# Two iterations of the routing in each of 24 blocks in place of three in each of 16, with the search behind them

### Which function is being tuned?

```python
EPS, N_ITERS, FETCH_K = (1.0, 50, 9.0 / 8.0)     # NQ, NKV = 256, 512; WIN = 128

def coor_descent(s, k):
    logk = jnp.log(jnp.asarray(k, s.dtype))
    def body(_, ab):
        a, b = ab
        a = EPS * (logk - jax.nn.logsumexp((s + b) / EPS, axis=-1, keepdims=True))
        b = -jax.nn.relu(s + a)
        return (a, b)
    a, b = jax.lax.fori_loop(0, N_ITERS, body, (jnp.zeros_like(s[..., :1]), -s))
    return jnp.exp((s + a + b) / EPS)
...
light_out = light_local_attn(x, gamma_light, wq_light, wkv_light, wo_light)
scores_q, idx_q = route(x, q_routing_token, NQ)        # route: coor_descent, then top_k
scores_kv, idx_kv = route(x, kv_routing_token, NKV)
routed_q = jnp.take_along_axis(x, idx_q[..., None], axis=1)
routed_kv = jnp.take_along_axis(x, idx_kv[..., None], axis=1)
routed_out = heavy_attn(routed_q, routed_kv, scores_kv, gamma_heavy, wq_heavy, wkv_heavy, wo_heavy)
routed_out = routed_out * scores_q[..., None]
heavy_out = jnp.zeros_like(x).at[jnp.arange(b)[:, None], idx_q].set(routed_out)
return light_out + heavy_out
```

### Which lines change?

`UP`, the number of turns of the loop over two chunks, goes from 2 to 3, and `PER`, the iterations in a block, from 3 to 2; the number ahead of the loop stays at 50 - 48 = 2. The third place for an iteration in a block, behind the second share of projections, is gone. The search keeps its 12 rounds, three a block, and moves from the fifth chunk to the seventh, with one chunk behind it. GpSimd copies the input of the eighth chunk before any scatter, and starts all 64 scatters after the search.

```diff
--- before.py
+++ after.py
@@ -1936,8 +1936,9 @@
         tok = r.sb("tok", [P, CT])
 
         rt = Descent(r, S)
-        UP = NC // 2
-        PER = 3
+        UP = NC - 1
+        PER, SEEK = 2, 3
+        REST = B * (NC - UP)
         AHEAD = ITERS - UP * B * CT * PER
         proj = [("x", h) for h in range(KD)] + [(n, j) for n in ("q", "k", "v") for j in range(CT)]
         SKIP = -(len(proj) + AHEAD) % 4
...
@@ -2103,11 +2104,8 @@
                     for kind, j in share[w][1]:
                         pe_unit(pe, u, 1 - s, kind, j)
                         u += 1
-                if descend:
-                    pe_sum(pe, u)
-                    u += 1
                 if select:
-                    pe_count(pe, u, PER * w + 2)
+                    pe_count(pe, u, SEEK * w + 2)
                     u += 1
             skip = -u % 4
             for _ in range(skip):
...
@@ -2161,17 +2159,12 @@
                 act.activation(y[:, w % 2], pu[:, u % 4, 0:D], ACT.Copy).then_inc(y_ready, 1)
                 act.drain().then_inc(free, 1)
                 u += 1
-                if descend:
-                    rt.act_exp(act)
                 if more:
                     for kind, j in share[w][1]:
                         act_unit(act, u, 1 - s, kind, j)
                         u += 1
-                if descend:
-                    act_log(act, u)
-                    u += 1
                 if select:
-                    act_count(act, u, PER * w + 2)
+                    act_count(act, u, SEEK * w + 2)
                     u += 1
             skip = -u % 4
             if skip:
@@ -2182,16 +2175,16 @@
                 if descend:
                     rt.dve_sum(dve)
                 if select:
-                    rt.dve_count(dve, c, PER * w)
+                    rt.dve_count(dve, c, SEEK * w)
                 if w < CT - 1 or nxt:
                     dve_max(dve, c, (w + 1) % CT)
-                for k in range(1, PER):
-                    if descend:
+                for k in range(1, SEEK):
+                    if descend and k < PER:
                         rt.dve_step(dve, c)
                         rt.dve_sum(dve)
                     if select:
-                        rt.dve_step_down(dve, c, PER * w + k - 1)
-                        rt.dve_count(dve, c, PER * w + k)
+                        rt.dve_step_down(dve, c, SEEK * w + k - 1)
+                        rt.dve_count(dve, c, SEEK * w + k)
                     if k == 1 and (w < CT - 1 or nxt):
                         dve_normalise(dve, c, (w + 1) % CT)
                 dve.wait_ge(y_ready, 1)
@@ -2205,7 +2198,7 @@
                 if descend:
                     rt.dve_step(dve, c)
                 if select:
-                    rt.dve_step_down(dve, c, PER * w + PER - 1)
+                    rt.dve_step_down(dve, c, SEEK * w + SEEK - 1)
 
         def dve_normalise(dve, c, w):
             dve.wait_ge(e_ready, 1)
@@ -2230,9 +2223,7 @@
                         for t in range(0, NT, CT):
                             pool.tensor_scalar(xn[:, t:t + CT, D + 2], tok[:], float(t * P), None, ALU.add)
                         pool.drain()
-                    if n == B * NC - 2:
-                        scatter_rows(pool, S, 0)
-                for n in (2, 1, 3):
+                for n in (0, 2, 1, 3):
                     scatter_rows(pool, S, n)
 
             @block.sync
@@ -2266,8 +2257,8 @@
                 with pe.Fori(0, UP) as _i:
                     pe_chunk(pe, 0, True, True, True)
                     pe_chunk(pe, 1, True, True, True)
-                for n in range(R4):
-                    pe_chunk(pe, n % 2, n < R4 - 1, n < R4 - 1, False, n == 0)
+                for n in range(REST):
+                    pe_chunk(pe, n % 2, n < REST - 1, n < REST - 1, False, n == 0)
 
             @block.scalar
             def _(act):
...
```

More of the change, by code:

```diff
@@ L2068, in pe_chunk @@
                 if select:
-                    pe_count(pe, u, PER * w + 0)
+                    pe_count(pe, u, SEEK * w + 0)
                     u += 1
@@ L2091, in pe_chunk @@
                 if select:
-                    pe_count(pe, u, PER * w + 1)
+                    pe_count(pe, u, SEEK * w + 1)
                     u += 1
@@ L2135, in act_chunk @@
                 if select:
-                    act_count(act, u, PER * w + 0)
+                    act_count(act, u, SEEK * w + 0)
                     u += 1
@@ L2154, in act_chunk @@
                 if select:
-                    act_count(act, u, PER * w + 1)
+                    act_count(act, u, SEEK * w + 1)
                     u += 1
@@ L2289, in _ @@
                 rt.act_scores(act)
-                for n in range(R4):
-                    act_chunk(act, n % 2, n < R4 - 1, n < R4 - 1, False, n == 0)
+                for n in range(REST):
+                    act_chunk(act, n % 2, n < REST - 1, n < REST - 1, False, n == 0)
             @block.vector
@@ L2306, in _ @@
                 rt.dve_scores(dve, c)
-                for n in range(R4):
-                    dve_chunk(dve, c, n % 2, UP + n // 2, n < R4 - 1, False, n == 0)
+                for n in range(REST):
+                    dve_chunk(dve, c, n % 2, UP + n // 2, n < REST - 1, False, n == 0)
 def phase_heavy(kit, S, early):
```

### Where does the old version spend its time?

The page is one execution under the profiler, slowest core; times in us unless marked ns, Lnnn a source line. Parts: engine busy times, 40 slices in busy tenths (PEclk is TensorE's granted clock), DMA queues, the critical chain, the costliest instruction groups (busy, mean ns, idle before and its releaser), DMA issues. The chain is left out here.

```text
span 2810.4 us, 47470 instructions
## 1 busy us (share of the span) xinstructions
PE 2295.2 (82%) x14317; PEld 1240.1 (44%) x14317; DVE 1683.8 (60%) x3710; ACT 1347.5 (48%) x2972; POOL 192.7 (7%) x339
## 2 busy tenths in 40 slices
PE   5669999875999774999999999999944477888878
PEld 2235556553666440343334433434333245555545
DVE  4788887613222445788877878878358344563323
ACT  2345654433222340467666666666722255555535
POOL 0111010000000001000000000000010000006300
PEclk7889999987999895799999999999977799999979
DMA  3000000010000023110101101000010000001000
GB/s 114 15 23 16 16 8 8 15 38 15 0 0 0 31 104 106 35 36 25 36 25 31 37 19 36 25 25 2 2 40 0 31 9 9 8 8 32 16 31 8
DMA packets 82298, 72.69 MB, mean 26 GB/s; under 512 B 21542, under 2 KB 79455, under 8 KB 82054
## 3 DMA queue, kind: packets, MB, share of 16 engines
q1 hardware_dynamic: 75142, 65.80, 7.6%
q0 software_dynamic: 3648, 2.15, 0.4%
q10 hardware_dynamic: 3264, 1.77, 0.3%
HBM read 50.05 MB, written 25.79 MB: 27 GB/s over the span
## 5 line engine op out<-in xcount | busy, mean ns | idle before, releaser
L1388 DVE TENSOR_REDUCE att_mx<-att_MX 128x1 f32<-128x512 f32 (+3 forms) x1280 | 704.5, 604 | 143.9 <-DVEq L1386 115.1
L1375 ACT ACTIVATE att_Pr<-att_ST 128x512 f32<-128x512 f32 (+3 forms) x1280 | 581.3, 542 | 303.2 <-ACTq L1374 288.9
L1257 PE MATMUL att_MX<-att_K,att_Q 48*128 48x512 bf16 (+3 forms) x1280 | 346.7, 362 | 78.4 <-PEq L1256 68.1
L1281 PE MATMUL att_ST<-att_Q,att_K 51*128 51x512 bf16 (+7 forms) x2560 | 338.8, 348 | 9.2 <-PEq L1279 7.7
L1301 PE MATMUL att_OV<-att_Pr,att_Vg 128*32 128x512 f32 (+3 forms) x2560 | 305.5, 550 | 0.1
L1257 PEld LDWEIGHTS att_MX<-att_K,att_Q 48*128 48x128 bf16 x1280 | 99.5, 94 | 392.7 <-issue 373.7
L1281 PEld LDWEIGHTS att_ST<-att_Q,att_K 51*128 51x128 bf16 (+1 forms) x2560 | 140.2, 94 | 92.9 <-issue 45.4
L500 PE MATMUL mix_pF<-mix_xm,cmw_Wfk 128*128 128x512 f32 x256 | 120.2, 621 | 20.8 <-ACT mix_kf L562 10.6
L926 PE MATMUL ffn_pF<-ffn_fT,ffn_w1T 128*128 128x512 f32 x256 | 118.2, 619 | 17.8 <-PEq L924 17.8
L518 PE MATMUL mix_pO<-cmw_Wfv,mix_kf 128*128 128x256 f32 x512 | 112.1, 380 | 2.5 <-ACT mix_sg L571 2.5
L965 DVE TENSOR_TENSOR ffn_o<-ffn_pO,ffn_b 128x256 f32<-128x256 f32 x32 | 13.6, 424 | 164.9 <-DVEq L964 164.9
(11 more groups left out here) (329 smaller groups left out, 3563.6 us busy)
## 6 DMA issues: line engine op xcount, KB each, us to landing
qk_pieces<-qkv_piece SPq DMA_DIRECT2D x48, 256.0 KB, 2.6
att_Q<-qk_pieces SPq DMA_DIRECT2D x384, 32.0 KB, 1.8
att_K<-qk_pieces SPq DMA_DIRECT2D x336, 32.0 KB, 1.8
mix_xin<-in_x SPq DMA_DIRECT2D x8, 512.0 KB
mix_xres<-in_x SPq DMA_DIRECT2D x8, 512.0 KB, 3.7
out<-x SPq DMA_DIRECT2D x8, 512.0 KB, 2.9
mod_wmod<-in_L_wmod SPq DMA_DIRECT2D x2, 1536.0 KB, 8.3
ffw_w<-in_w SPq DMA_DIRECT2D x2, 1024.0 KB, 6.9
```

Of the source, the lines that this page charges most:

```text
L1257: mm = pe.matmul(MX[:, (u[0] + half) % 3, 0:cols], Q[k, 0, mxg[1], c, p, rr * P:(rr + 1) * P], K[k, 0, mxg[1], w, p, 0:cols], start=True, ...
L1281: mm = pe.matmul(ST[:, 2 * p + half, r0:], K[k, part, eg[1], n // CT, p, n % CT * P:(n % CT + 1) * P], Q[k, part, eg[1], c, p, r0:], start ...
L1375: act.activation(Pr[:, e % 2, 2 * half + p, r0:], ST[:, 2 * p + half, r0:], ACT.Exp).then_inc(p_ready, 1)
L1388: return dve.tensor_reduce(mx[:, c % 2, half, p, rr, w:w + 1], MX[:, (u[0] - 1) % 3, 0:cols], AX.X, ALU.max)
```

### How long did it take before?

| what | value |
|---|---|
| median of 3 runs | 2805.77 us |
| the profiled execution's own time | 2812.24 us |
| its span | 2810.4 us |
| mean granted clock of TensorE, share of full | 0.912 |
| busy: TensorE, VectorE, ScalarE, GpSimd | 82%, 60%, 48%, 7% |
| local attention, busy of TensorE in 2250 to 2500 us | 199.0 of 250 us |
| local attention, busy of TensorE in 2550 to 2650 us | 89.4 of 100 us |
| wait of TensorE for the iterations' sums in 2200 to 2690 us, total (longest) | 43.5 us (6.8) |
| granted clock of TensorE in 2670 to 2680 us | 0.50 |
| local attention, busy of GpSimd in 2550 to 2650 us | 64.4 of 100 us |

### What was expected?

The prediction took lock-step local-attention chunks, then bare scatters up to the barrier, as the bound. Chunks, search and scatters ended the phase 17 us later than before; with 2 us for the clock it forecast 2825 us, range 2811 to 2848 us.

### Faster or slower?

The edit cost 1.5% of the run time.

The changed kernel takes 2849.82 us (median of 4 runs, 2847.53 to 2851.21), the kernel before 2806.43 us (4 runs, 2803.81 to 2810.28): a ratio of 1.0153, interval 1.0135 to 1.017, 43 us slower. The profiled run of the changed kernel took 2847.53 us, with a span of 2845.8 us and a mean granted clock of 0.907.

A forecast was written before the change was run, and what follows sets the result against it.

The forecast's parts named there:

- bare stretch: End of local attention: 87 us of scatters with only one 43 us chunk left behind the search, so 44 us uncovered.
- the sum: Local attention from 2239 us: six 51 us chunks, 61 us search, 87 us scatters, ending 2693 us, 17 us later than before.
- the price of a chunk with two iterations: Local attention: 51 us expected a chunk, in place of 61.3 us for one with three iterations or the search.
- lower reading of 48.5 us: Local attention: time of a chunk with two iterations if only the sums' own work of the third iteration falls away.
- The ceiling of 56 us a chunk: Local attention: time of a chunk with two iterations if two thirds of the third-iteration chunk's extra 15 us stay.
- The cold clock: Start of heavy attention: TensorE begins after 44 idle us with its granted clock at half; 2 us added.
- The other side: Local attention: two iterations hide fully in TensorE's idle time, chunk 47 us, kernel 2801 us; chance of faster 0.07.

### Why was the prediction wrong, though its direction held?

**The main cause was named.** (A chunk is four blocks of one batch, eight in all; six carry iterations after the change, the seventh the search. A block result is the row in which VectorE finishes a block.) The prediction said that the scatters, hidden before under three chunks that lasted longer, would stand bare behind the one chunk left. They do. In the changed kernel the search ends at 2625 us, the last block result comes at 2663.2 us, and the 64 scatters last until 2708.0 us; the engines stand still until the heavy attention's first matmul at 2720.4 us, 57.1 us after the last block result in place of 9.2 us. That is 47.9 us lost. Holding the scatters back in the old kernel, with nothing else changed, cost 46.0 us (2852.85 us against 2806.87 us). Starting them early in the changed kernel, by fixed indices that need no search, brought it from 2849.8 us to 2807.0 us. Halving the number of scatter instructions at the same rows written brought 2805.6 us. The loss of 43 us is the bare scatters, less the 9 us that the local attention gained.

**The size of the bare stretch came out right partly by luck.** Predicted were 44 us, from 87 us of scatters and a last chunk of 43 us; measured were 44.7 us from the last block result to the end of the scatters. But the scatters took 83.0 us, not 87, and only 38.3 us of work were left behind their start, not 43, since they start 5.3 us after the last block result of the seventh chunk, when the eighth is already under way. The 87 us were read where the other engines worked beside the scatters; 64 at the 1.28 us named with them would be 82 us. The two errors cancel. What was not in the sum is the tail of the phase ahead of the barrier: between the end of the last scatter and the loads of the heavy attention lie 6.9 us, where the sum, set on the last store before (2675.9 us, loads at 2678.2 us), allows 2.3 us.

**The step that failed is the price of a chunk with two iterations.** It was put at 51 us, on the guess that the third iteration was the dearest because it had the least work to hide behind. Measured were 54.7 us (mean of the second to sixth chunk). With 34 iterations in the same 16 blocks, two in each, the kernel gained only 26 us (19.4 us of it in the local attention), 5.1 us a chunk for the third iteration, a third of the 15.0 us that three cost. TensorE's wait for the sums fell from 8.4 to 4.8 us a chunk and not to nothing, and each sum that is left keeps its own work on TensorE; no row had priced that work, from which the prediction took its lower reading of 48.5 us. The first chunk's store left at 2290.0 us, where the sum had it; the five chunks behind it took 3.7 us more each, 19 us in all, and the search took the 61 us that were counted. So the first scatter started at 2625 us in place of 2606 us. From the sum the last store would have come 27 us earlier than before; it came 11.4 us earlier, and counted from the phase's first copy the spreading brought 9.2 us. By an estimate from these numbers the kernel would have taken about 2831 us without the 19 us, inside the range. The ceiling of 56 us a chunk, an even third, was the better reading and was given too little weight; set into the same sum it gives 2855 us, beyond the 2848 us at which the range ended.

**The cold clock cost nothing more than before.** Counted were 2 us for TensorE starting at half clock after the idle stretch. The granted clock was indeed 0.50 through that stretch, and 0.54 in 2720 to 2730 us. But before it was 0.50 as well when the heavy attention began (2680 to 2690 us), and the stretch from its first matmul to the end took 125.4 us after against 126.6 us before.

**The other side had the wrong condition.** It asked that two iterations hide fully in TensorE's idle time, with a chunk of 47 us. No chunk with two iterations came below 52.5 us in the changed kernel.

**The whole miss, and a remainder.** The forecast lay 25 us too low. The trace accounts for about 16: 19 us for the chunks, 4.6 us for the tail, less 4 us for the scatters, less the 2 us for the clock and 1.2 us behind it. About 8 us are the difference between medians and profiles: from median to median the change cost 43.4 us, from one profiled run to the other 35.3 us, the profiled run of before being 5.8 us above its median and that of after 2.3 us below its own. Of the run-to-run difference a part lies ahead of the local attention, whose start moved by up to 8.6 us among the profiles behind the same instructions; no run separates it further.

### What carries over to other kernels?

Work that is hidden has its own length and needs that much time behind its start: when a stage that feeds it moves towards the end of a phase, set the length of the hidden work beside what is still left to run, up to the barrier. Here the search moved by two chunks for a gain of 9 us in the local attention and uncovered 48 us. Before fitting such a tail under compute, count its instructions: half as many scatters that wrote the same rows took half the time. That is not yet a gain to be had here, as each scatter takes 128 tokens of the 2048 of a batch, and the kernel with half of them offers only half of the tokens. And where several equal pieces of work share a loop in lock step, hold a guess that one of them is dearer against an even share, and let the range reach both: here the even share was the nearer one.

### What did the runs show of the hardware?

- An indirect scatter on GpSimd, one offset for each of 128 partitions, took 973 ns at the median and mostly came 1.28 us after the one ahead, whether 16 or 8 instructions wrote the same rows of a set. The landing took 2.1 to 2.4 us at the median and overlapped with the next ones.
- From the first to the end of the last, 64 scatters took 83.0 us where the other engines stood still for the second half of them, and 87.2 us before and 86.1 us in the kernel with early scatters, where the others worked throughout. That their work is the reason was not tested.
- Between the end of the last scatter and the first load of the next phase lay 6.9 us in the changed kernel, 7.1 us in the old kernel with late scatters and 4.0 us with 32 scatters. What passes in that time no row shows.
- The chunks of this kernel are not alike: with two iterations they took 52.5 to 55.9 us in one profile of the changed kernel, with three 59.8 and 63.1 us before. In the changed kernel TensorE waited 3.7 and 3.6 us for a sum at 2353 and 2461 us, at the start of every second chunk, where its loop begins a new turn; before, the one such turn had a wait of 5.3 us at 2367 us. That the turn of the loop is the reason was not tested.
